# A two-layer decoder on one core: the last part's expert results scattered back by GpSimd block by block, and TensorE products regrouped

## The diff under test

- Stage 6 of the last part: `rows_out` and `gather` go. GpSimd first scatters, for each token and choice, an "owner" number into an array in HBM by sorted slot (16 indirect transfers, `owners`), one load brings it back (`owners_in`), and then each block's 128 result rows are scattered from SBUF to their token's place (`give`, 23 indirect transfers). Two plain loads a group (`fetch`) then bring the rows for the combine.
- The causal mask is added with two 64-row products on different row groups, with a stacked half identity, in place of two 128-row ones.
- The keys and values of the second attention use two row groups of 64: two transposes in place of four, and 64-row products in pairs.
- The values of the first attention are computed once for each tile and copied to two places in a zeroed array, in place of twice with a mask.
- The loads of `w_out2`, `w_out3` and `b_out` are issued by SP, not ScalarE, in part after the zeroing of the sorted arrays.
- `MERGED` is another list.

```diff
+RETURNED = (len(PARTS) - 1, 6)
+ROWS_BACK = 2 * TPART[-1] * P
+OWNER = 16
...
-        down.append([("s_down", p, st, k)] + ([("rows_out", p, st, q)] if js[-1] == quads(p)[q][-1] else []))
+        if (p, st) == RETURNED:
+            out_steps = [("give", p, st, j) for j in js]
+        else:
+            out_steps = [("rows_out", p, st, q)] if js[-1] == quads(p)[q][-1] else []
+        down.append([("s_down", p, st, k)] + out_steps)
...
+    if (p, st) == RETURNED:
+        out += [("owners", p, st, k) for k in range(len(PARTS[p]))] + [("owners_in", p, st)]
...
 MERGED = (
...
+                elif kind == "fetch":
+                    p, n = PART[g], order.back[g, 6]
+                    for r in range(2):
+                        sp.wait_ge(given[r], 16 * sum(len(js) for js in quads(p)[r::2]))
...
+                    for c in range(2):
+                        at = c * TPART[p] + first_tile(g)
+                        sp.dma_start(rows_back[n % 2][:, c], rows_given[at * P:(at + TILES) * P].rearrange("(t s) d -> s t d", s=P)
+                                     ).then_inc(fetched[WITHIN[g]], 16)
...
+                elif kind == "owners":
...
+                            pool.indirect_dma_start(
+                                out=owners, out_offset=bass.IndirectOffsetOnAxis(owner_slot[:, TILES * k + i, c:c + 1], 0),
+                                in_=owner_at[:, TILES * k + i, c], in_offset=None).then_inc(owners_done, 16)
+                elif kind == "give":
+                    p, st, j = step[1:]
+                    m = order.mix["s_down", p, st, j]
+                    pool.wait_ge(owners_in, 16)
+                    pool.wait_ge(mix_done[m % 2], m // 2 + 1)
+                    pool.indirect_dma_start(
+                        out=rows_given, out_offset=bass.IndirectOffsetOnAxis(owner_of[:, j, 0:1], 0),
+                        in_=rows_y[st][:, y_use(p, st, j // 4) % 2, j % 4], in_offset=None).then_inc(given[j // 4 % 2], 16)
...
-            for st in (2, 3):
-                act.dma_start(w_out[st], t[f"w_out{st}"]).then_inc(w_out_in[st], 16)
-            for st in (3, 6):
-                act.dma_start(b_out[st][:].rearrange("p (e c) -> p e c", e=E),
-                              t[f"b_out{st}"].rearrange("e p c -> p e c")).then_inc(b_out_in, 16)
...
-                    for half in range(2):
-                        bank = take(u + half)
...
-                        for i in range(4):
-                            seq = 4 * half + i
-                            for a in range(2):
-                                ins = pe.matmul(bank[a * S:(a + 1) * S, i * D:(i + 1) * D], xT_in[:, seq * S:(seq + 1) * S],
-                                                w_attn[:, 2 * D:3 * D], start=True, stop=True)
...
+                    for i in range(TILES):
+                        ins = pe.matmul(bank[:, i * D:(i + 1) * D], xT_in[:, i * P:(i + 1) * P], w_attn[:, 2 * D:3 * D],
+                                        start=True, stop=True)
...
-                    pe.matmul(bank, w_xk, ctxT[:], start=True, stop=True).then_inc(light_full[bank_of[u]], 1)
-                    bank = take(u + 1)
-                    for i in range(TILES):
-                        ins = pe.matmul(bank[:, i * D:(i + 1) * D], ctxT[:, i * P:(i + 1) * P], w_xv, start=True, stop=True)
...
+                    for h, bank in enumerate(halves):
+                        pe.matmul(bank[:, 0:2 * P], w_xk[S * h:S * h + S], ctxT[S * h:S * h + S], start=True, stop=True)
+                    for i in range(2):
+                        for h, bank in enumerate(halves):
+                            ins = pe.matmul(bank[:, (2 + i) * D:(3 + i) * D], ctxT[S * h:S * h + S, i * P:(i + 1) * P],
+                                            w_xv[S * h:S * h + S], start=True, stop=True)
...
-                    for bank in halves:
-                        pe.matmul(bank, identb, causal, start=True, stop=False)
+                    for h, bank in enumerate(halves):
+                        heads = slice(S * h, S * h + S)
+                        pe.matmul(bank, twice[heads], causal[heads], start=True, stop=False)
```

More of the change, by code:

```diff
@@ L148, in last @@
     each = [[("combine", g, 6), ("ln_stats", g, 5), ("ln_scale", g, 5), ("store", g)] for g in gs]
-    out = [("gather", g, 6) for g in gs[:2]] + each[0][:2]
+    how = "fetch" if (p, 6) == RETURNED else "gather"
+    out = [(how, g, 6) for g in gs[:2]] + each[0][:2]
     for k, steps in enumerate(each):
         more = each[k + 1][:2] if k + 1 < len(gs) else []
-        out += more[:1] + steps[2:] + ([("gather", gs[k + 2], 6)] if k + 2 < len(gs) else []) + more[1:]
+        out += more[:1] + steps[2:] + ([(how, gs[k + 2], 6)] if k + 2 < len(gs) else []) + more[1:]
     return out
 def routing(p, st):
-    return [("route", p, st)] + [("scatter", p, st, k) for k in range(len(PARTS[p]))]
+    out = [("route", p, st)] + [("scatter", p, st, k) for k in range(len(PARTS[p]))]
+    if (p, st) == RETURNED:
+        out += [("owners", p, st, k) for k in range(len(PARTS[p]))] + [("owners_in", p, st)]
+    return out
 def tracks():
@@ L184 @@
         "cummean": "PD", "ctx_l": "PAS", "ctx_kv": "PA", "x_q": "PA", "x_scores": "PDA", "x_turn": "PA", "x_values": "PD",
-        "w_last": "S", "store": "S"}
+        "w_last": "S", "store": "S", "owners": "G", "owners_in": "S", "give": "G", "fetch": "S"}
 def work(step):
@@ L211 @@
[L211 to L215, removed]
+    "334634343C4C5ACCB4AA6(BBA4C%46*C3B6BC4A46(ABBA)B3C4CAB3BCA4CAABBBACC3BBCACA3B6(B46BA(CCABBCACA53BB43BA4CAC%B",
@@ new lines @@
+    "B*CAC8(BAB!)A!BA9C!BBAC9ACC89!BBFBGAACFGC3CBFBCAFHBB(AGFB(AHFCGFCBCAFBCGAHAB3B5FB64AHFCGFCBCAABC8HBAB!FB!GA9",
+    "3!CF9CBFC4GAH8ABFC9!BABHABFC%CB3*CF4HAGMAFBCLAGFMB(L)AHBFCBGFCBCAABCKALHBKBFMBGAFCFCBCGFHAHABFCG3(B38B645334",
+    "!A4!A9(B!AFC9CFBCBGA8CA9F!BBHBAHFCGACFBCB3CA3HB%6F4*(B)3H34MF4ALGMALFCGFCBKBCFLGHKAMFBFCGAHAB(FBBAHF5GFCFCBC",
+    "GAACB8HBAB!AB!A9FCCBFBCGACF!BFBH9AHAG(8BCF9CBFCA!ABC3AHBFBHBAGMFLCGFMBCLAHFCBFGCKAHLABKB5B%F*MGF(KH)AMFGFCFx",
+    "xGxCAxFHxBxBCxAxAH8CF!BB!ABN9(FGF!GHFC9A3CBFCB4C8A93!BN3B(H%4A*4HFBMAG(LFCGAMFBCLCAFBCNGKFHLBFBHGKAMABACFCBF",
@@ new lines @@
+    ")BCGACFTTHBFBHGAABPCFQTCB3CP5PQ8QxHxP6T!xPQ!xPFxQRx9xGA!T3TF(69xP4(BPCQP%QRx3Bx34(xxPH)4TT8*PQPRA9xAQx!BxPxB",
+    "ATQTPCxPxFxQRxBGACTATCPBPQCPAxQRxBPxBTPQPRAQBTACPPQC3BRBPARTFCTFCFHBBXHGA(FBGAMFLCFCBGCAFBHcACAFMBBWBAGFCLFC",
+    "BHGAWFBVCFGW8HVHFbUFHGFWbAFaHGbFCaFWBBZ!VU(KYbLb%K*a(b)MaW5VHVAUHBUVMVA!LU9MCVLUCAWXBBCKXVA!LUKVC9AMB89!BKBM",
+    "UFGFWNxGZxFdaWxxZxVHxZaxFWx(aAVZCGFaCUBZNVHAUBCAFWBBFGbVFWaWGFFWGNZHAaHVFBWFHVCAGUZWBUWAYFVBWVCFcbV8TGTHU!UV",
+    "FbXV!PaUQ9PTbVHPQUF!QxWaxxPHxPVTMUQPZRVxaUxQxWZxLTP9TbPQP8WaxQx9PxbVxPQWPRVxxRTQUTTMPVT!LxUxPWQKFLxRVxGexPgT",
@@ L216 @@
+    "kjlV2jkWjl2jkrjlZ2kbnjjkbj2jklqnja2jkjl2qjkjlp2bklajnjqkjZ2kjlaj2qnljpqjkrslZbpj2kjk2leanjbgjkj2jkj2llkjnjl2",
+    "hjkjl2kqjnjkjl2qjknqjp2jljlkspj2hkqjlk2pjnjksjlnj2kjl2jkjl2jkjl2khjjkjlnj2kjl2jkjl2jkjl2kjjhkjl2jnkjl2jklj2l",
+    "nnnrjikjnjkkj2jl2jkjl2jkmjl2krjnjqkj2jkljl2qjkjlp2jkjl2kjnmjkjlm2jkmqj2jmkjqm2kqmp2lmljjpsrlkjnjkjl2jkjl2jkj",
+    "l2jkjlkmjjkmjlmqjkjmjkqmjqpmmlpsljkqmjlkmpjjmksjlmjkmjljmkljmlmssqqpqqqppsqps",
 )
@@ L271, in __init__ @@
                     seen[kind] = self.nth[e, step, kind] + 1
+        self.back = {}
+        for _, step in merged:
+            if step[0] in ("gather", "fetch"):
+                self.back[step[1:]] = len(self.back)
         self.place_banks(merged)
@@ L327, in decoder @@
         w_xq, b_xq, w_xk, b_xk, w_xv, b_xv = (small[k] for k in ("w_xq", "b_xq", "w_xk", "b_xk", "w_xv", "b_xv"))
-        identb, causal, earlier, every = (small[k] for k in ("identb", "causal", "earlier", "every"))
+        identb, twice, causal, earlier, every = (small[k] for k in ("identb", "twice", "causal", "earlier", "every"))
         w_gate, b_gate = ({st: small[f"{k}{st}"] for st in (3, 6)} for k in ("w_gate", "b_gate"))
@@ L416, in decoder @@
         expert_of = {(p, st): sb(f"expert_of{p}{st}", [P, 32], I32) for p in range(len(PARTS)) for st in (3, 6)}
+        after_gates = picked[:].rearrange("p e c -> p (e c)").bitcast(U32)
+        n_at = 2 * TPART[RETURNED[0]] * OWNER
+        owner_at = after_gates[:, 0:n_at].rearrange("p (t c o) -> p t c o", c=2, o=OWNER)
+        owner_of = after_gates[:, n_at:n_at + BLOCKS[RETURNED[0]] * OWNER].rearrange("p (j o) -> p j o", o=OWNER)
+        owner_slot = sb("owner_slot", [P, TPART[RETURNED[0]], 2], U32)
+        block_of = sb("block_of", [P, TPART[RETURNED[0]], 2])
         over = sb("over", [P, E, TMAX])
@@ L489, in decoder @@
         back_in = sems("back_in", 2)
+        owner_at_in = sem("owner_at_in")
+        owners_done = sem("owners_done")
+        owner_slots_known = sem("owner_slots_known")
+        owners_in = sem("owners_in")
+        given = sems("given", 2)
+        fetched = sems("fetched", len(PARTS[RETURNED[0]]))
         probs2_done = sem("probs2_done")
@@ L508, in z_of @@
```

(131 more changed lines are left out.)

47 lines of the change are left out of this document (23 added, 24 removed).

## The computation

```python
x = _layernorm(x + _L0_attn_ref(x, ...))            # 16 heads of 8, causal
x = _layernorm(x + _L0_xattn_ref(x, ctx, tok, ...)) # 8 dense experts, 128 -> 256 -> 128, gated
x = _layernorm(x + _L0_ffn_ref(x, ...))             # top 2 of 8 experts, 128 -> 128 -> 128
x = _layernorm(x + _L1_attn_ref(x))                 # causal mean over the sequence
x = _layernorm(x + _L1_xattn_ref(x, ctx, ctx, ...)) # one head; keys and values from ctx (64 wide)
x = _layernorm(x + _L1_ffn_ref(x, ...))             # top 2 of 8 experts, 128 -> 512 -> 128
```

## The kernel as it stood

| | before |
|---|---|
| time, median of 3 (lowest to highest) | 824.86 us (820.14 to 825.03) |
| the profiled execution: time, span | 828.64 us, 826.8 us |
| TensorE products, busy | 717.3 us (87%) |
| VectorE / ScalarE / GpSimd, busy | 529.9 us (64%) / 481.4 us (58%) / 377.0 us (46%) |
| mean granted TensorE clock | 0.93 |
| chain that ended last: PE, DVE, ACT, issue, POOL, DMA | 75%, 11%, 7%, 3%, 2%, 1% |

### One profiled run, no edit

One profiled execution on the slowest core, in us unless ns is written; L12 is line 12 of the kernel. 1 busy time (PEld: TensorE's weight loads), 2 busy tenths in 40 slices (PEclk: granted clock), 3 DMA queues, 4 the chain that ended last, 5 costly groups with the idle time before them and its releaser, 6 DMA issues.

```text
span 826.8 us, 18466 instructions
## 1 busy us (share of the span) xinstructions
PE 717.3 (87%) x6064; PEld 608.9 (74%) x6064; DVE 529.9 (64%) x2091; ACT 481.4 (58%) x1215; POOL 377.0 (46%) x425
## 2 busy tenths in 40 slices
PE   5779999999999999958799999789999899978820
PEld 3456888878788899845587888578998689868820
DVE  3777776888987785698678688564624386305304
ACT  3546565575656565446577656458756688636522
POOL 1816000516527450577770067763177652553343
PEclk9999999999999999987899999769999799979975
DMA  9920000000002244212233222846787557767421
GB/s 295 310 54 2 2 1 2 13 2 14 14 2 78 64 117 110 61 33 71 81 94 91 65 56 61 278 122 188 205 227 217 148 163 203 209 176 204 128 60 51
DMA packets 113260, 88.34 MB, mean 107 GB/s; under 512 B 21392, under 2 KB 96912, under 8 KB 112912
## 3 DMA queue, kind: packets, MB, share of 16 engines
q1 hardware_dynamic: 102176, 66.43, 29.2%
q0 software_dynamic: 8192, 16.79, 6.9%
q10 hardware_dynamic: 2800, 3.94, 1.5%
HBM read 59.93 MB, written 27.20 MB: 105 GB/s over the span
## 4 chain that ended last, share of the span: by engine, by line
PE 75%; DVE 11%; ACT 7%; issue 3%; POOL 2%; DMA 1%; ACTq 1%; DVEq 0%; POOLq 0%; SPq 0%
PE mix L1256 13%; PE hid L1280 11%; PE mix L1301 10%; PE light L1186 4%; PE hid L1238 4%; PE light L1208 4%; PE hid L1239 3%; PE hid L1240 3%; ACT x_all L788 3%; PE light L1195 3%; PE light L1265 2%; PE light L1218 2%; PE light L1226 2%; PE light L1136 2%; PE light L1179 2%
## 5 line engine op out<-in xcount | busy, mean ns | idle before, releaser
L684 POOL DMA_INDIRECT rows_back<-rows_done,slot x128 | 121.7, 950 | 136.0 <-issue 61.3
L669 POOL DMA_INDIRECT rows_sorted<-x_all,slot x128 | 124.9, 976 | 87.9 <-DVE slot L1056 50.3
L1256 PE MATMUL mix<-late 128*128 128x128 f32 x1024 | 124.9, 276 | 0.3 <-DVE z L986 0.3
L1256 PEld LDWEIGHTS mix<-late 128*128 128x128 f32 x1024 | 121.0, 192 | 4.9 <-issue 2.4
L822 ACT ACTIVATE hidden_s<-hid,early 128x128 f32<-128x128 f32 x340 | 96.5, 370 | 45.9 <-PE hid L1280 45.7
L1008 DVE TENSOR_TENSOR rows_y<-mix,b_out 128x128 f32<-128x128 f32 x170 | 43.7, 288 | 118.0 <-PE mix L1301 107.5
L808 ACT ACTIVATE late<-hid 128x512 f32<-128x512 f32 x128 | 75.0, 596 | 54.9 <-PE hid L1240 48.9
L1280 PE MATMUL hid<-rowsT,early 128*128 128x128 f32 x680 | 95.7, 287 | 11.0 <-ACT rowsT L828 11.0
L1280 PEld LDWEIGHTS hid<-rowsT,early 128*128 128x128 f32 x680 | 87.0, 200 | 16.5 <-ACT rowsT L828 15.9
L1301 PE MATMUL mix<-late,hidden_s 128*128 x680 | 92.0, 280 | 2.2 <-ACT hidden_s L822 1.0
L1301 PEld LDWEIGHTS mix<-late,hidden_s 128*128 128x128 f32 x680 | 84.4, 195 | 3.6 <-issue 3.4
(11 more groups left out here) (147 smaller groups left out, 1369.8 us busy)
## 6 DMA issues: line engine op xcount, KB each, us to landing
early<-in_w_in SPq DMA_DIRECT2D x85, 258.0 KB, 3.3
rows<-rows_sorted SPq DMA_DIRECT2D x38, 256.0 KB, 3.1
rows_done<-rows_y SPq DMA_DIRECT2D x38, 256.0 KB, 2.6
staged<-in_w_in SPq DMA_DIRECT2D x85, 64.5 KB
rows_sorted<-rows SPq DMA_DIRECT2D x2, 1984.0 KB, 13.5
x_all<-in_x SPq DMA_DIRECT2D x8, 256.0 KB, 8.8
rows_sorted<-x_all,slot POOLq DMA_INDIRECT x128
rows_back<-rows_done,slot POOLq DMA_INDIRECT x128
```

Of the source, the lines that this page charges most:

```text
L669: pool.indirect_dma_start(out=rows_sorted[p], out_offset=bass.IndirectOffsetOnAxis(slot[p, st][:, TILES * k + i, c:c + 1], 0), in_=x_all[: ...
L684: pool.indirect_dma_start(out=rows_back[n % 2][:, c, i], out_offset=None, in_=rows_done[p], in_offset=bass.IndirectOffsetOnAxis(slot[p, st ...
L1256: ins = pe.matmul(mix[:, m % 2, i * D:(i + 1) * D], hidden[:, k % 2, c, i * P:(i + 1) * P], w_out[2][:, e, c], start=(c == 0), stop=(c == ...
```

## Timing with the edit

Run time went down by 3.5%.

The kernel after takes 795.72 us (median of 4 runs, 790.32 to 797.46) against 824.94 us: a ratio of 0.9653 (95% interval 0.9607 to 0.9698), 29 us less. The predicted time was 786 us, with a range of 770 to 808.

A forecast was written before the change was run, and what follows sets the result against it. TensorE was taken to bound the kernel, busy for 87% of the span. From 824.9 us the prediction took 23 for TensorE work, 14 for the end and 2 for the start: 786 us, range 770 to 808.

The forecast's parts named there:

- The products: Regrouped TensorE products: about 30 us of work off together, counted as 23 because attention also waits on VectorE and ScalarE.
- the first values: First attention's values: 256 half-width records in 16.2 us become 64 full ones in 7 us, 9 us off.
- the masks: Causal mask products, 19.3 us in 64 records: as two half-height row groups they should overlap, 7 us off.
- the second keys and values: Second attention's keys and values, 12.4 and 11.9 us: they halve when row groups overlap, 11 to 12 us off.
- the transposes: Context transposes of the second attention: fewer of them, 2 us off.
- The 7 us that the prediction kept back: TensorE work: of about 30 us saved only 23 counted, since the attention also waits on VectorE and ScalarE.
- The end: After the last product: one scatter and a plain load replace 16 gathers; combining starts near 799 us, 14 us off.
- The start: Kernel start: ScalarE issues loads until 8.3 us and TensorE waits for it; moving loads takes 2 us off.
- The sum: Whole kernel: 824.9 less 23, 14 and 2 makes 786 us, range 770 to 808.
- Where TensorE waits: TensorE over the whole span: only two stretches wait on others, the start and the last 35 us.
- GpSimd keeping up: Last part: about 49 us of scatters added against 20 of gathers removed; GpSimd, 46% busy, should keep up.
- a route to a slower kernel: Last blocks: late GpSimd scatters keep VectorE's result buffers full, TensorE stalls, new order loses the rest: 836 us; slower 0.03.

## Review

### Why the prediction was right in direction and size, and where it was 10 us off

The main cause of the gain is the TensorE work that the regrouped products save. Put alone into the kernel before they took it from 825.45 to 798.07 us (ratio 0.9695), and taking them out of the kernel after cost 24.1 us (795.72 to 819.78). The new order alone gained nothing (827.68 us, ratio 1.003).

- **The products.** The prediction took 30 us of TensorE work off and counted 23 of it as time. The five groups of regrouped products shrank by 27.3 us (65.1 to 37.8), and the time by 24 to 27: their mechanism held. Of the single terms, the first values were put too high (9 us, measured 7.0); the masks (7, measured 6.6), the second keys and values (11 to 12, measured 12.0) and the transposes (2, measured 1.7) came out. The 7 us that the prediction kept back because the attention waits on other engines were nearly all too many; with 3 us too many in the work, the two errors partly cancelled, which is luck.
- **The end.** The prediction counted 14 us. Behind the last product 35.2 us became 21.7, 13.6 less, and the combine began 7.3 us behind the last product, as forecast. With the store and gathers put back, the kernel after took 807.04 us, 11.3 us more. This step held in the new order; in the old one the return path cost more than it saved (803.47 us with it and the moved loads, 798.07 without).
- **The start.** The prediction gave 2 us for ScalarE's loads. ScalarE did begin 3.3 us earlier (5.07 in place of 8.38 us), but it next waits for `ffn_pack`, another load: the step that TensorE needs moved from 9.48 to 9.20 us. The step failed by following only the wait that was removed and not the one behind it. With the loads put back on ScalarE the product that needs this step began at 10.05 us in place of 9.94, and the kernel took 793.48 us, no slower.
- **The sum.** Here the prediction lost most of its 10 us: it has no term for the new order. With the regrouped products and without the return path, old order and old loads made 798.07 us, new order and moved loads 807.04, and no run of the one was as fast as any run of the other. Moving the loads back gave only 2 to 3 us, so most of these 9 us (7 by the ratios to the kernel before) go to the new order. The return path's 11.3 us at the end are real, but they hardly more than pay for it: return path, new order and loads together add 2 to 4 us to the products alone, and not 14, and the spread of the runs does not tell that from nothing.
- **Where TensorE waits.** The prediction began with the reading that only the start and the last 35 us wait on others. The trace of the kernel before does not say so: of 109.5 us in which TensorE idles, 22.3 lie in the first 80 us and 35.2 behind the last product, and 52 us in between. That middle is what the new order changed. It has three waits of TensorE of 5.75, 2.30 and 5.15 us near 500 us, and of 5.82, 2.38 and 5.14 us without the return path; with the same products in the old order the longest wait there is 2.43 us. The chain that ended last runs there over GpSimd's scatters and gathers, one each 1.26 us. The new order alone, with the products of before, has the same three waits (5.74, 2.30 and 4.93 us), but GpSimd has only 2% of its chain, against 12% in the kernel after, and it lost only 2 us. The likely reading is that shorter products let GpSimd's queue end last in this order; no run changed GpSimd's work in that stretch, so it is not shown.
- **GpSimd keeping up.** The prediction argued from its 46% busy share that it would keep up with the scatters of the last part. In the new order it did: the last product ends at 771.75 us with the return path and at 771.96 without it. In the old order it did not: with all of the change but the new order the kernel took 803.47 us, still faster than before, and TensorE stood for 12.4 us in one wait. The prediction named a route to a slower kernel in which VectorE cannot free its result buffers. The wait came by another: 16 owner scatters, 20.4 us, stood ahead of the gathers of the part before on GpSimd, and VectorE waited 14.7 us for these gathers with the next block's results behind them in its list.

How much of what the new order loses lies near 500 us, and how much in the slower first 80 us (26.9 us of TensorE idle time against 24.2 with the products alone), was not separated; between 320 and 440 us it idles for 7.9 us less than with the products alone.

### What to carry to other kernels

In this kernel, with TensorE busy for nearly nine tenths of the span, work removed from it came off almost one to one; measure such a part alone, for it may be the whole gain. A new order of steps needs a term of its own in the sum, even if it is only there to make room for another part: list the waits of the engine that bounds the kernel, with the order and without it. New work ahead of the end goes into an engine's queue: look at what stands behind it there, in that stretch, and not at the engine's share of the span. Where an engine waits at the start, follow the second wait before crediting the removal of the first.

### What the hardware showed

The issue of a load itself took longer while the transfer engines were full. The same load of a group's context took SP 2.68 us to issue at 39.08 us, where the DMA engines were busy for 0.93 of the time (39 to 42 us), and 0.60 us at 60.30 us, where they had been idle (0.00 from 58 to 60 us). In the kernel before it took 4.29 us at 36.93 us. Kernel after, timeline of SP:

```profile
39.08 2.68 SPq L584 DMA_DIRECT2D ctx_tok<-in_ctx  x1
...
60.30 0.60 SPq L584 DMA_DIRECT2D ctx_tok<-in_ctx  x1
```

Moving four loads from ScalarE to SP did not make the first 40 us move more data: 303 GB/s before, 299 after, and 307 in the kernel after with the loads put back. The Trainium skill, "DMA: Bandwidth & Descriptors", Issuing engines are not separate DMA queues, says that loads from any engine share the same 16 DMA engines, and issuing from several saves only the time of issuing; these runs agree, with 795.72 us with the loads on SP and 793.48 us with them on ScalarE.
